# Two-best experts: gate logits with the gate as the weight and the rows moving, turned back one tile later

**Profiler page.** The page is one execution under the profiler, slowest core; times in us unless marked ns, Lnnn a source line. Parts: engine busy times, 40 slices in busy tenths (PEclk is TensorE's granted clock), DMA queues, the critical chain, the costliest instruction groups (busy, mean ns, idle before and its releaser), DMA issues. The chain is left out here.

```text
span 3269.4 us, 63188 instructions
## 1 busy us (share of the span) xinstructions
PE 3054.6 (93%) x25558; PEld 2292.9 (70%) x25558; DVE 2345.2 (72%) x6201; ACT 1100.4 (34%) x1925; POOL 940.7 (29%) x1001
## 2 busy tenths in 40 slices
PE   6999999899599978898999999999999978998999
PEld 4777666566377755577788888888888865777544
DVE  5888355210278889765898999999899875887666
ACT  3554321122155669654222222222222204554000
POOL 2333000133324310000454345345445432332000
PEclk9999999999799999998999999999999978999999
DMA  4100220144400000302000000000000002000000
GB/s 133 41 28 2 75 75 19 45 105 114 141 28 28 15 12 1 129 26 88 3 6 5 4 6 5 5 6 5 4 5 6 5 3 93 28 28 2 13 20 20
DMA packets 82688, 112.16 MB, mean 34 GB/s; under 512 B 12256, under 2 KB 62688, under 8 KB 82016
## 3 DMA queue, kind: packets, MB, share of 16 engines
q1 hardware_dynamic: 76256, 99.60, 9.2%
q0 software_dynamic: 6144, 8.52, 1.4%
HBM read 87.00 MB, written 21.10 MB: 33 GB/s over the span
## 5 line engine op out<-in xcount | busy, mean ns | idle before, releaser
L2028 POOL TENSOR_TENSOR pk_hisig<-pk_hihot,pk_sigs 128x512 f16<-128x512 f16 x512 | 520.3, 1043 | 665.9 <-DVE pk_hihot L2302 664.4
L2125 PE MATMUL pk_ps<-X,ew_downT 128*128 128x256 f32 x2048 | 480.6, 385 | 0.0
L2171 PE MATMUL pk_ps<-ew_up,pk_act_h 128*128 128x256 f32 x2048 | 461.5, 384 | 1.7 <-DVE pk_act_h L2290 1.7
L2171 PEld LDWEIGHTS pk_ps<-ew_up,pk_act_h 128*128 128x128 f32 x2048 | 390.5, 192 | 57.7 <-issue 2.0
L2125 PEld LDWEIGHTS pk_ps<-X,ew_downT 128*128 128x128 f32 x2048 | 381.1, 191 | 60.1 <-issue 14.8
L2036 ACT ACTIVATE pk_act_h<-pk_ps 128x512 f32<-128x512 f32 x256 | 152.9, 598 | 546.6 <-PE pk_ps L2125 546.6
L2303 DVE TENSOR_TENSOR pk_lohot<-pk_iota_h,pk_ps 128x1024 f16<-128x1024 f16 x256 | 311.1, 1215 | 0.0
L575 DVE TENSOR_REDUCE a_mx<-a_ps_s 128x8 f32<-128x1024 f32 x192 | 225.3, 1216 | 42.2 <-PE a_ps_s L440 42.2
L580 DVE TENSOR_TENSOR a_probs<-a_ps_s,a_mx 128x1024 f32<-128x1024 f32 x192 | 225.3, 1215 | 0.0
L2495 PE MATMUL mo_ps<-mw_we,mo_xnT 128*128 128x512 f32 x512 | 224.3, 597 | 0.0
L586 DVE RECIPROCAL a_rden<-a_ps_o 128x256 f32<-128x256 f32 x96 | 167.8, 1748 | 71.5 <-PE a_ps_o L466 71.5
(11 more groups left out here) (352 smaller groups left out, 5244.2 us busy)
## 6 DMA issues: line engine op xcount, KB each, us to landing
ro_w<-in_L_W SPq DMA_DIRECT2D x16, 1024.0 KB, 7.4
a_ctx_t<-in_ctxT SPq DMA_DIRECT2D x24, 512.0 KB, 3.8
a_tau<-in_tau SPq DMA_DIRECT2D x24, 256.0 KB, 4.1
a_delta<-in_delta SPq DMA_DIRECT2D x24, 256.0 KB, 4.4
X<-in_x SPq DMA_DIRECT2D x4, 1024.0 KB, 9.6
row_dram<-sh_row SPq DMA_DIRECT2D x8, 512.0 KB, 3.1
sum_dram<-sh_new SPq DMA_DIRECT2D x8, 512.0 KB, 2.9
X<-sum_dram SPq DMA_DIRECT2D x4, 1024.0 KB, 9.2
```

The lines of the kernel that those rows point to most:

```text
L2028: ins = pool.tensor_tensor(hisig[:, buf, n, :, :, :], hi, sig2.broadcast_to([P, TP, 2, ECH]), ALU.mult)
L2125: ins = pe.matmul(hid.bank(f"h{c}")[:, j * 2 * P:(j + 1) * 2 * P], downT[:, k, e * P:(e + 1) * P], XT[:, p, k, :], start=(k == 0), stop=(k ...
L2171: ins = pe.matmul(tail.bank("y")[:, 0:D], act_h[:, p % 2, c, s * P:(s + 1) * P], up[:, c, :], start=(c == 0), stop=(c == ECH - 1))
```

**Starting point.**

| | us |
|---|---|
| median of 3 runs | 3268.81 (3266.28 to 3269.26) |
| the profiled execution, its own time | 3271.11 |
| its span in the profile | 3269.4 |
| PE busy over the span | 3054.6 (93%) |
| DVE busy over the span | 2345.2 (72%) |
| gate logits (L2480), PE busy, 128 records | 16.5 |
| expert matmuls (L2495), PE busy, 512 records | 224.3 |
| turned columns (L2469), PE busy, 64 records | 9.2 |
| gate logits read (L2524), DVE busy, 16 records | 2.8 |

**Computes.**

```python
def _L3_ffn_ref(x, gate_w, expert_w):            # x is the layer-normed input
    NUM_EXPERTS, TOP_K = 8, 2
    xf = x.reshape(Bb * Tt, C)                   # 4096 rows of 256
    logits = xf @ gate_w.T                       # 4096 x 8
    w, sel = jax.lax.top_k(logits, TOP_K)
    w = jax.nn.softmax(w, axis=1)
    w_full = jnp.zeros((n, NUM_EXPERTS))
    w_full = w_full.at[jnp.arange(n)[:, None], sel].add(w)
    expert_out = jnp.einsum('nc,edc->ned', xf, expert_w)
    out = jnp.einsum('ne,ned->nd', w_full, expert_out)
    return out.reshape(Bb, Tt, C)
...
x = x + _L3_ffn_ref(_layernorm(x), L3_ffn_gate_w, L3_ffn_expert_w)
```

**Modification.** The gate is laid out with its 8 columns at the front of 32, the others zero. It is now the weight, and a tile's turned rows move; tile u of the group goes to column group u, so that its logits come out in partitions 32u to 32u + 7 of one bank, with the rows along the free axis. ScalarE copies that bank to SBUF, TensorE turns it back in one transpose before tile 3 of the turn (at the start: right away), and VectorE reads all four tiles' logits in one copy. VectorE's work on the weights moves from before tile 2 to before tile 3.

```diff
+        lgT = sb("lgT", [P, P])
...
 ScalarE, columns_and_gate(g, s), behind the two copies of the turned columns:
+                first.wait_full(act, g, "lg0")
+                first.take(act.activation(lgT[:, :], first.bank("lg0")[:, 0:P], ACT.Copy), "lg0")
                 act.wait_ge(diff_ready, g + 1)
                 act.activation(e2[:, :], e2[:, :], ACT.Exp).then_inc(e2_ready, 1)
...
             def gate_logits(g, s):
                 for n in range(2):
                     first.wait_taken(pe, g, f"xt{n}")
-                for n in range(2):
-                    first.claim(pe, g, f"lg{n}")
-                    for u in (2 * n, 2 * n + 1):
-                        for k in range(KC):
-                            ins = pe.matmul(first.bank(f"lg{n}")[:, (u % 2) * MOE:(u % 2 + 1) * MOE],
-                                            xnT[:, s, k, u * P:(u + 1) * P], gate[:, k, :], start=(k == 0),
-                                            stop=(k == KC - 1))
-                    first.filled(ins)
+                first.claim(pe, g, "lg0")
+                for k in range(KC):
+                    for u in range(G):
+                        ins = pe.matmul(first.bank("lg0")[32 * u:32 * u + 32, 0:P], gate[:, k, :],
+                                        xnT[:, s, k, u * P:(u + 1) * P], start=(k == 0), stop=(k == KC - 1),
+                                        skip_group_check=True)
+                first.filled(ins)
+
+            def turned_logits(g):
+                first.wait_taken(pe, g, "lg0")
+                first.claim(pe, g, "lg1")
+                first.filled(pe.transpose(first.bank("lg1")[:, 0:P], lgT[:, :], ident[:, :]))
...
                     if u == 2 and more:
                         gate_logits(g + 1, 1 - s)
+                    if u == 3 and more:
+                        turned_logits(g + 1)
...
             gate_logits(0, 0)
+            turned_logits(0)
             turns(pe, turn)
...
             def weights(g, s):
                 link = Tally(gate_link, g, 11)
-                for n in range(2):
-                    first.wait_full(dve, g, f"lg{n}")
-                    first.take(dve.tensor_copy(lg[:, 2 * n:2 * n + 2, :], first.bank(f"lg{n}")[:, 0:2 * MOE].rearrange(
-                        "p (u e) -> p u e", u=2)), f"lg{n}")
-                for n in range(2):
-                    use = f"lg{n}"
-                    m = first.at[use]
-                    dve.wait_ge(first.taken[m % first.n_banks], g * (first.per // first.n_banks) + m // first.n_banks + 2)
+                first.wait_full(dve, g, "lg1")
+                first.take(dve.tensor_copy(lg[:, :, :], first.bank("lg1")[:, 0:P].rearrange(
+                    "p (u e) -> p u e", u=G)[:, :, 0:MOE]), "lg1")
+                first.wait_taken(dve, g, "lg1")
...
-                    if u == 2 and more:
+                    if u == 3 and more:
                         weights(g + 1, 1 - s)
...
-        moe_w = Ahead(nc, "mw", "right", [("gate", [P, KC, MOE], F32, chunked(a["L3_gate"])),
+        moe_w = Ahead(nc, "mw", "right", [("gate", [P, KC, P // G], F32, chunked(a["L3_gate"])),
...
-    a["L3_gate"] = turned(i["L3_ffn_gate_w"])
+    a["L3_gate"] = np.zeros((D, P // G), np.float32)
+    a["L3_gate"][:, 0:MOE] = np.asarray(i["L3_ffn_gate_w"]).T
```

**Outcome.** The edit hardly moved the run time (-0.24%).

The changed kernel took 3261.47 us (median of 17 runs, 3258.77 to 3264.23), against 3269.16 us for the kernel before in as many runs (3266.02 to 3272.40). That is 7.7 us less; the ratio is 0.9976, 95% interval 0.9969 to 0.9983.

What follows compares the result with a forecast made beforehand. The prediction took TensorE to bound the last stage: 3268.8 us, less 7.7 over seven turns and 1.5 at the start, gives 3259.6 us, range 3256.5 to 3264.0.

Steps and rivals of the forecast that it cites:

- TensorE's stream sets the time of the last stage, and the gate's matmuls stand in it: Last stage, two-best experts: whatever leaves TensorE's stream leaves the time; 1.10 us a turn, 7.7 us over seven turns.
- The gate's 16 records were bound by loading 128 columns of weights, 106 ns each, and would run four at a time in four column groups, at 27 ns: Gate logits in each turn: 16 records, set by weight loading, fall from 1.69 us to 0.43 us in four column groups.
- Changing between shapes costs 0.05 us: TensorE in each turn: allowance of 0.05 us for changing between shapes, beside 0.11 us for turning the logits back.
- At the start, at half the clock, 1.8 us are saved, 1.5 counted: Stage's start: records shrink from 3.56 to about 0.9 us, then some 0.8 us of waiting for ScalarE's copy and turning back.
- Making the weights one tile later brings no new wait: VectorE's weights ahead of tile 3: next group's first read at 4.8 us, bank free at 5.9, TensorE needs it at 7.7.
- The strongest rival: Gate in the last stage: records keep 107 ns, 0.4 us more in each of eight, 3272 us; chance of slower 0.03.

**Why the prediction was right in its mechanism and too large in its size.**

The prediction was 3259.6 us, a gain of 9.2 us; the gain was 7.7 us, on the side forecast and inside the range. The 95% interval of the ratio makes the gain 5.6 to 10.1 us, so the medians alone would not tell the forecast from the result; the steps are judged by the traces.

- **TensorE's stream sets the time of the last stage, and the gate's matmuls stand in it.** Right. A turn went from 30.13 to 29.23 us with TensorE busy throughout in both, and what left its stream left the time. Seven turns make 6.3 us, the start 0.86 us, together the 7.2 to 7.3 us by which the stage grew shorter in the traces. What was put into the stream came on top in the same way: with the gate's matmuls issued twice, 0.44 us more of them, a turn took 29.66 us.

- **The gate's 16 records were bound by loading 128 columns of weights, 106 ns each, and would run four at a time in four column groups, at 27 ns.** Right in the second half, and this is the main cause of the gain: four matmuls with 32 columns of weights each stream at once. The gate's piece fell from 1.69 to 0.57 us. With the same matmuls all sent to one column group it took 1.86 us, a turn 30.52 us and the kernel 3271.43 us, 0.1% above the kernel before: narrow weights alone bring nothing. There a record with 128 moving columns takes (1.86 - 0.13) / 16 = 108 ns, about as long as one with 128 columns of weights and 8 moving took before. With the eight matmuls issued twice, 16 more records added 0.44 us, 27.5 ns each, 3.9 times the pace of one group. The Trainium skill, page TensorEngine Tiling (Array Packing), section Theoretical Speedup, gives up to four times for a dimension of at most 32; the trace agrees. That the 106 ns before were the loading of the weights is argued from their equality with a record of 128 by 128, 109 ns: no run changed the width of the weights under 8 moving columns.

- **Changing between shapes costs 0.05 us.** This is the step that failed in its size. The change to narrow weights and back costs 0.33 to 0.35 us. It shows in two places, 0.13 us in the gate's piece beyond what its records need, and 0.19 us in the expert tile behind it, 7.06 us where the others take 6.87. With the same eight matmuls split over two visits a turn grew by 0.33 us and nothing else was added. The 106 ns records before had also cost the tile behind them about 0.10 us (20.70 us for three tiles, where 3 x 6.87 are 20.61), so the net miss is 0.2 us in a turn: 0.90 saved where 1.10 was forecast, 1.4 us over seven turns. With the 0.6 us that the start fell short (below) the stage in the traces is 2.0 us short of the 9.2 forecast, the medians 1.5. The Trainium skill, page TensorEngine Tiling (Array Packing), section Key Properties, says that changing the tiling mode drains TensorE; the trace agrees with a fixed price for each change, though it does not show what the engine does in that time.

- **At the start, at half the clock, 1.8 us are saved, 1.5 counted.** Mis-sized, half right. From the first gate record to the first expert matmul the start lost 1.61 us (3.56 to 1.95), but the expert tile that follows gave 0.76 back, so 0.86 were left. The clock rose at the same distance from the stage's start in both traces, about 11.8 us, so the work that moved forward inside the stretch at 1.2 GHz was only replaced by other work at 1.2 GHz: what was saved there counted for about half. That the two distances agree is partly luck. With the same code in the start the clock rose after 8.9 us in another kernel, and the start was 1.5 us shorter; a single trace does not fix what the start gained in the median.

- **Making the weights one tile later brings no new wait.** Right. VectorE's first read of the next group came 4.5 us after TensorE's first matmul of it (4.8 forecast, 4.0 before), and TensorE has no idle time in any turn. What the deferral is worth was measured by undoing it: with the logits turned back at once, TensorE waits for ScalarE's copy and a turn takes 29.65 us, 0.42 more. That is 2.9 us over seven turns in the trace, though the medians, 3262.8 and 3261.5 us, do not separate it from their spread.

The strongest rival, that the column groups would not overlap, would have ended at 3272 us; the kernel with all the narrow matmuls in one group took 3271.4. That the two are so close is partly luck. The rival reckoned 0.4 us more in a turn from 0.11 us for the turn back and 0.3 us of waiting for it; the turn did grow by 0.39 us, but without any wait, by the turn back, by 0.17 us in the gate and by some 0.09 us in the tile behind.

**What to carry to other kernels.**

A matmul with few columns on its moving side can cost as much as a full one: here 106 ns a record with 8 columns moving, 109 ns with 128. With the operands exchanged, four such products can go to four column groups, 32 output partitions each, and stream at once, at 27.5 ns a record. The exchange pays only through the groups: in one group it cost a little more than the form it replaced (1.86 us against 1.69). Count a fixed price for each visit to the narrow shape (here 0.33 us, and 0.11 us for the turn back, against 1.25 us saved by the records), put all the narrow matmuls into one visit, and turn the result back after other work has covered the copy out of PSUM (worth 0.42 us a turn by the trace). A saving inside a stretch at the low clock counts about half if the clock rises no earlier for it (0.86 of 1.61 us here).

**What the runs showed of the hardware that was not expected.**

- A change between 128-column and 32-column weights and back costs TensorE 0.33 to 0.35 us at 2.4 GHz, of which 0.13 to 0.15 show in the narrow matmuls and 0.19 to 0.20 in the wide ones behind them. When TensorE waited for another engine's copy right after the narrow matmuls, the second part was not seen in the three tiles behind (20.60 us), though the turn back ahead of them took 0.33 us instead of 0.11.
- In the start of the stage the clock was at 1.2 GHz in all six traces, with nearly the same code. It fell in the 5.0 us in which TensorE had nothing to do, in five traces 0.3 to 0.9 us after TensorE ran dry and in one 3.7 us after, and rose 8.5 to 12 us after the stage's start, with TensorE at work. The stretch lasted 13.6 us in three traces and 10.2 us in three. The traces do not show what sets the moments.
